# Early load of the second pair's biases, and zero masks made one step ahead instead of two

**Profiler page.** One profiled execution on the slowest core, in us unless ns is written; L12 is line 12 of the kernel. 1 busy time (PEld: TensorE's weight loads), 2 busy tenths in 40 slices (PEclk: granted clock), 3 DMA queues, 4 the chain that ended last, 5 costly groups with the idle time before them and its releaser, 6 DMA issues.

```text
span 2134.5 us, 37961 instructions
## 1 busy us (share of the span) xinstructions
PE 2087.7 (98%) x14639; PEld 1948.2 (91%) x14639; DVE 1871.9 (88%) x2521; ACT 1011.2 (47%) x1432; POOL 628.1 (29%) x633
## 2 busy tenths in 40 slices
PE   8999987999999999999999999999999999999997
PEld 8999976999999999999999999999999999999997
DVE  6999966999889888988889888988898889898898
ACT  4788842334443444344434444454444443444345
POOL 0444543325321332133222422142214321332101
PEclk9999999999999999999999999999999999999999
DMA  5545358886333332333223323233223322332220
GB/s 179 181 153 167 123 163 263 251 257 216 104 100 103 114 114 90 104 109 116 98 99 109 119 95 103 99 125 104 99 99 114 109 99 100 114 114 94 85 89 31
DMA packets 104454, 267.25 MB, mean 125 GB/s; under 512 B 12856, under 2 KB 51520, under 8 KB 103008
## 3 DMA queue, kind: packets, MB, share of 16 engines
q1 hardware_dynamic: 83344, 196.41, 27.0%
q0 software_dynamic: 20240, 67.78, 10.9%
q10 hardware_dynamic: 704, 0.79, 0.1%
HBM read 210.39 MB, written 37.77 MB: 116 GB/s over the span
## 4 chain that ended last, share of the span: by engine, by line
PE 77%; DVE 4%; DMA 3%; issue 2%; SPq 0%; ACT 0%; DVEq 0%; ACTq 0%; POOLq 0%
PE l_acc L1264 11%; PE l_acc L1266 10%; PE l_acc L1265 10%; PE l_score L1206 10%; PE l_score L1207 10%; PE l_score L1208 10%; PE l_extra L1208 5%; PE l_extra L1207 5%; PE l_extra L1206 5%; DMA bias_scratch<-l_bias_t 2%; DVE l_pt_lo L1430 1%; DVE l_ring L1563 1%; DMA bias_scratch<-bias_t 1%; SPq L1079 0%; DVE xt L1563 0%
## 5 line engine op out<-in xcount | busy, mean ns | idle before, releaser
L1264 PE MATMUL l_acc<-l_vp_hi,l_pt_hi 128*128 128x258 f32 x1984 | 561.4, 283 | 3.5 <-DVE l_pt_lo L1430 2.8
L1266 PE MATMUL l_acc<-l_vp_hi,l_pt_lo 128*128 128x258 f32 x1984 | 559.1, 282 | 0.0
L1265 PE MATMUL l_acc<-l_vp_lo,l_pt_hi 128*128 128x256 f32 x1984 | 558.3, 281 | 0.0
L1122 POOL TENSOR_TENSOR l_w_lo<-w_raw,l_w_hi 128x512 fp32r<-128x512 f32 x182 | 285.9, 1571 | 853.4 <-ACT l_w_hi L1310 852.8
L1330 ACT ACTIVATE l_ring<-l_ring 128x1024 f32<-128x1024 f32 x163 | 173.0, 1061 | 534.4 <-DVE l_ring L1563 534.4
L1264 PEld LDWEIGHTS l_acc<-l_vp_hi,l_pt_hi 128*128 128x128 f32 x1984 | 375.0, 189 | 7.7 <-DVE l_pt_lo L1430 3.0
L1265 PEld LDWEIGHTS l_acc<-l_vp_lo,l_pt_hi 128*128 128x128 f32 x1984 | 376.5, 190 | 3.3
L1266 PEld LDWEIGHTS l_acc<-l_vp_hi,l_pt_lo 128*128 128x128 f32 x1984 | 375.4, 189 | 0.0
L1330 ACT ACTIVATE xt<-xt 128x1024 f32<-128x1024 f32 x91 | 96.6, 1061 | 312.4 <-DVE xt L1563 312.4
L1563 DVE TENSOR_TENSOR l_ring<-l_ring,l_shift 128x1024 f32<-128x1024 f32 x163 | 218.8, 1343 | 0.6
L1206 PE MATMUL l_score<-qt_hi,kt_hi 128*128 128x512 f32 x512 | 203.6, 398 | 10.2 <-DVE l_ring L1500 7.1
(11 more groups left out here) (271 smaller groups left out, 4876.1 us busy)
## 6 DMA issues: line engine op xcount, KB each, us to landing
l_bias_t<-bias_scratch SPq DMA_DIRECT2D x149, 512.0 KB, 3.2
bias_t<-bias_scratch SPq DMA_DIRECT2D x75, 512.0 KB, 3.2
adj_n<-in_adj_dram SPq DMA_DIRECT2D x8, 2048.0 KB, 9.3
at_scratch<-l_raw SPq DMA_DIRECT2D x64, 256.0 KB, 2.4
w_raw<-in_L_gnn_Wv_dram POOLq DMA_DIRECT2D x64, 256.0 KB, 3.3
w_raw<-in_L_gnn_Wq_dram POOLq DMA_DIRECT2D x60, 256.0 KB, 3.3
w_raw<-in_L_gnn_Wk_dram POOLq DMA_DIRECT2D x56, 256.0 KB, 3.3
l_bias_t<-at_scratch SPq DMA_DIRECT2D x42, 256.0 KB, 3.5
```

The costliest lines, as they stand in the source:

```text
L1122: nc.gpsimd.tensor_tensor(lo, w_raw[w % 2][:], hi.bitcast(f32), ALU.subtract).then_inc(w_lo_pool, 1)
L1264: nc.tensor.matmul(o[:, 0:VW], pt_hi[p % 2][:, rc, rows], v_hi, start=first, stop=False)
L1265: nc.tensor.matmul(o[:, 0:D], pt_hi[p % 2][:, rc, rows], v_lo, start=False, stop=False)
L1266: return nc.tensor.matmul(o[:, 0:VW], pt_lo[p % 2][:, rc, rows], v_hi, start=False, stop=end)
```

**Starting point.**

| what | before |
|---|---|
| median of 3 runs (lowest, highest) | 2137.58 us (2134.73, 2137.83) |
| the profiled execution: its time, its span | 2136.28 us, 2134.5 us |
| TensorE busy in the span | 98% |
| VectorE busy | 88% |
| ScalarE busy | 47% |
| GpSimd busy | 29% |
| 300 to 320 us: TensorE busy, VectorE busy, DMA share | 14.27 of 20 us, 10.26 of 20 us, 0.95 |
| 440 to 460 us: the same | 20.00 of 20 us, 19.48 of 20 us, 0.87 |

**Task.**

```python
q = (x @ Wq).reshape(h, n, d)
k = (x @ Wk).reshape(h, n, d)
v = (x @ Wv).reshape(h, n, d)
a = jnp.einsum('hnd,hmd->hnm', q, k) * scale
a = a + spatial_encoding + edge_encoding      # both are adj
mask = spatial_encoding == 0.0
a = jnp.where(mask, -1000000.0, a)
a = jax.nn.softmax(a, axis=-1)
a = jnp.where(mask, 0.0, a)
out = jnp.einsum('hnm,hmd->hnd', a, v)
out = out.transpose(1, 0, 2).reshape(n, h * d)
return out @ Wout
```

**Change tried.** The buffer of the second pair's bias (`bias_t1`) and that of the third (`bias_t2`) now lie in memory that the first layer uses for its `weight` tiles. SyncE loads the second pair's bias at the end of the first layer. VectorE makes its mask first of all in the second layer, and the mask of every later pair `step + 1` right behind `add_bias(step)`; GpSimd issues `add_mask(1)` before its first splits of weights and `add_mask(step + 1)` in a step, where it was `step + 2`. At step 10 ScalarE does the extra items first, and at step 7 VectorE does them early.

```diff
+        weights_of = keep("weights_of", [P, 2 * RC * BANK])
+        bias_t1, bias_t2 = (weights_of[:, i * RC * BANK:(i + 1) * RC * BANK].rearrange("p (k q) -> p k q", q=BANK) for i in (1, 0))
...
-        weight = [sb(f"weight{i}", [P, 2, IB]) for i in range(RING)]
+        weight = [g["weights_of"][:, i * 2 * IB:(i + 1) * 2 * IB].rearrange("p (j i) -> p j i", j=2) for i in range(RING)]
...
                 sp.dma_start(head_raw[C + i], wq[:, :, i * D:(i + 1) * D]).then_inc(head_in[C + i], 16)
+            for r in range(RC):
+                sp.dma_start(g["bias_t1"][:].rearrange("p k (r i) -> p k r i", r=RC)[:, :, r, :], bias_v[1, 0][:, :, r, :]).then_inc(g["bias_second"], 16)
...
-            for p in range(1, BIAS):
+            for p in range(2, BIAS):
                 load(p)
...
+            add_mask(1)
             for w in range(2):
                 w_lo_half(w)
                 load_w(w + 2)
             for step in range(STEPS):
                 h, s = divmod(step, HS)
-                if step == 0:
-                    add_mask(1)
-                    add_mask(2)
                 for item in extras(step):
                     if item in ws and ws[item] + AHEAD < NW:
                         w_lo_half(ws[item] + AHEAD)
                         load_w(ws[item] + 2 * AHEAD)
-                if 0 < step < HS - 2:
-                    add_mask(step + 2)
+                if 0 < step < HS - 1:
+                    add_mask(step + 1)
...
+                if step == BEHIND:
+
+                    for item in extras(step):
+                        extra_hi(item)
+                        if item in ws:
+                            w_hi_half(ws[item] + AHEAD)
...
-                for item in extras(step):
+                for item in extras(step) if step != BEHIND else ():
                     extra_hi(item)
...
+            zero_mask(1)
             rows_lo(0)
...
-                early = extras(step)[:1] if step == LAG - 1 else []
+
+                early = [i for i in extras(step) if i[0] != "count"] if step == C - 1 else extras(step)[:1] if step == LAG - 1 else []
                 if step < PAIRS - 1:
                     add_bias(step)
+                    if 0 < step < HS - 1:
+                        zero_mask(step + 1)
                     for item in early:
                         extra_lo(item)
...
                 if step == 0:
-                    zero_mask(1)
                     out_weights_lo(0)
-                if step + 2 < HS:
-                    zero_mask(step + 2)
```

More of the change, by code:

```diff
@@ L60, in gnn_two_layers @@
         bias_t0 = keep("bias_t0", [P, RC, BANK])
+        weights_of = keep("weights_of", [P, 2 * RC * BANK])
+        bias_t1, bias_t2 = (weights_of[:, i * RC * BANK:(i + 1) * RC * BANK].rearrange("p (k q) -> p k q", q=BANK) for i in (1, 0))
         mask_t0 = keep("mask_t0", [P, RC, BANK], mybir.dt.bfloat16)
         mask_first, added_first = whole.enter_context(nc.semaphore("mask_first")), whole.enter_context(nc.semaphore("added_first"))
-        bias_first = whole.enter_context(nc.semaphore("bias_first"))
+        bias_first, bias_second = whole.enter_context(nc.semaphore("bias_first")), whole.enter_context(nc.semaphore("bias_second"))
         wo_first = whole.enter_context(nc.semaphore("wo_first"))
@@ L979, in layer1 @@
         wo_hi, wo_lo = sb("wo_hi", [P, KT, D], f32r), sb("wo_lo", [P, KT, D], f32r)
-        bias_t = [g["bias_t0"]] + [sb(f"bias_t{i}", [P, RC, BANK]) for i in range(1, BIAS)]
+        bias_t = [g["bias_t0"], g["bias_t1"], g["bias_t2"]]
         run = sb("run", [P, RC, BANK])
@@ L1032, in layer1 @@
         wo_in, wo_hi_done, wo_split = sem("wo_in"), sem("wo_hi_done"), sem("wo_split")
-        bias_in, bias_kept = [g["bias_first"]] + [sem(f"bias_in{i}") for i in range(1, BIAS)], [sem(f"bias_kept{i}") for i in range(BIAS)]
+        bias_in, bias_kept = [g["bias_first"], g["bias_second"]] + [sem(f"bias_in{i}") for i in range(2, BIAS)], [sem(f"bias_kept{i}") for i in range(BIAS)]
         masked, bias_added = sem("masked"), [g["added_first"]] + [sem(f"bias_added{i}") for i in range(1, BIAS)]
```

**Effect.** The edit cost 2.6% of the run time.

| what | before | after |
|---|---|---|
| median (lowest, highest) | 2137.70 us (2134.73, 2140.44), 4 runs | 2195.66 us (2193.03, 2196.04), 4 runs |
| ratio, 95% interval | | 1.0263 [1.0245, 1.0281] |
| span of the profiled execution | 2134.5 us | 2193.5 us |
| TensorE, VectorE busy | 98%, 88% | 96%, 85% |
| landing of the accumulating transfer, median | 4.7 us | 5.3 us |

A forecast was written before the change was run, and what follows sets the result against it. It took steps 1 to 10 to wait for transfers and steps 15 to 28 to be bound by full TensorE and VectorE. Terms -5 + 6 + 11 = +12 us, trimmed to +10, gave about 2148 us, between 2130 and 2163.

The forecast's parts named there:

- A new loop of one step: Second layer's first 32 pairs: mask p+1 made after addition p, so addition, mask, issue and transfer chain, 7.2 us a step.
- Its length: Addition 1.22, mask 0.68, issue about 0.6, transfer 4.7 us: 7.2 against 6.5 in steps 15 to 31, costing 11 us.
- GpSimd's order: Steps 1 to 10: GpSimd issues the accumulation behind its weight split; seven steps at 0.8 us each, 6 us more.
- The gain of 5 us at the start: The 4.98 us wait for the second pair's masked bias goes, its bias being loaded before the layer; partly lost at step 1.
- The other side: Spread-out transfers land in 3.9 us, loop 6.4 us, first ten steps gain 7 us, later lose nothing: 2128 us; faster 0.27.
- Nothing is made up later: Work delayed in the second layer's first 32 pairs is not recovered afterwards, because TensorE is busy to the end.
- the likeliest case, slower: Whole kernel slower than before, about 2148 us, chance 0.61, against same 0.12 and faster 0.27.

**Why the prediction was wrong in its size.**

**Main cause.** With the masks made one step ahead instead of two, the accumulating transfer lies between one addition of biases and the next. An addition can't begin until its own mask has been made behind the one before, and the transfer of that mask issued by GpSimd and landed. Where the issue follows the mask at once that is mostly about 8 us (in one step 1.83 + 0.57 + 5.57 = 7.97). Where a split of weights still holds GpSimd up, it is about 10 to 13 us, since GpSimd issues the transfer only after it has waited for ScalarE, split and issued a weight load. Steps 1 to 31 took 279.6 us, before 212.8. With two steps of lead put back and all else of the change kept, the kernel took 2136.01 us, a ratio of 1.0001 [0.9981, 1.0020] to the kernel before. With the lead left at one step and only the order on GpSimd turned round (accumulation ahead of the splits) it took 2155.52 us: about 40 of the 58 us belong to that order under the short lead, and 18 us to the loop itself. Of the 18, 13 went in a single run in which the transfer moved half of each mask (2142.39 us).

The order costs this much only under the short lead. With masks two steps ahead, made behind the addition, the time from the masks to the issues was 73.4 us in all, more than the 58.7 us of the changed kernel, and the kernel took 2143.95 us.

Point by point:

- *A new loop of one step (addition, mask, issue, transfer).* Right. In the changed kernel every addition from step 2 on follows its transfer by 4.5 to 7.4 us, and the four intervals between the additions of steps 15 to 19, without a late issue, are 7.4 to 8.0 us each.
- *Its length, 7.2 us a step, which for the steps from 15 on came to 11 us.* Too short, and the second term that was too small. The 4.7 us taken for the transfer were its median landing before. The trace before had longer ones where it counts, in the only two additions that waited for their transfer: 304.85 - 299.29 = 5.56 us in step 1 and 315.05 - 309.52 = 5.53 us in step 3, from the issue to the addition.

```profile
299.29 0.93 POOL L1163 DMA_DIRECT2D l_bias_t<-l_xh_raw  x1 [3.23 <-DVE l_xh_raw L1488]
304.85 1.23 DVE L1500 TENSOR_TENSOR l_ring<-l_score,l_bias_t 128x1024 f32<-128x1024 f32 x1 [4.98 <-DMA l_bias_t<-l_xh_raw]
...
309.52 0.93 POOL L1163 DMA_DIRECT2D bias_t<-wo_raw  x1 [2.80 <-DVE wo_raw L1488]
315.05 1.23 DVE L1500 TENSOR_TENSOR l_ring<-l_score,bias_t 128x1024 f32<-128x1024 f32 x1 [1.26 <-DMA bias_t<-wo_raw]
```

After, the median landing is 5.3 us and the step at 450 us shows 5.57 us from the issue to the addition. I also let the mask begin only after the whole addition (1.22 us, the trace has 1.14), which goes the other way. With the accumulation ahead of the splits, steps 15 to 28 went at 8.1 us each, before 6.5, and steps 15 to 31 took 25.7 us more than before (134.36 against 108.62), not 11. Some of that is given back elsewhere: the kernel as a whole is 18 us slower.

- *GpSimd's order (accumulation behind the split), 6 us: seven steps at 0.8 us, all among the first ten.* This is the step that failed: measured, it is worth 40 us. Moving the accumulation ahead of the splits took off 40 us, and the trace has the same sum, 58.7 against 17.8 us from the end of the masks to the issues. In the changed kernel 12 of 30 accumulations were issued 2.5 to 6.3 us behind their mask instead of 0.6 us: those of pairs 2, 4, 6, 8, 10, 12, 14, 20 and 27 to 30. Beyond the 0.6 us, the five in steps 1 to 9 cost 16 us, and the seven behind them, for which the sum had no term, 24 us. I had priced the 3.7 us from a split to the issue as mostly hidden. It is not hidden, because the split itself comes late: it waits for ScalarE's copy, that waits for TensorE's product of the same step, and the product stands behind the step's scores, which can't begin until the addition of the step before is done.

Step 3 of the changed kernel shows this path. Its scores began at 314.39 us, its product ended at 321.38, ScalarE's copy ran from 321.90 to 322.52, and the split began at 322.61, when the mask had been ready since 322.06:

```profile
314.15 0.38 PE L1227 MATMUL l_acc<-l_ones,wo_raw 128*128 128x2 bf16 x8 [8.71 <-DVE wo_raw L1497]
314.39 0.77 PE L1209 MATMUL l_score<-qt_hi,kt_hi 128*128 128x512 f32 x1
...
321.10 0.28 PE L1211 MATMUL l_extra<-l_xh_hi,l_w_lo 128*128 128x256 f32 x1
...
321.90 0.62 ACT L1313 CAST l_w_hi<-w_raw 128x512 fp32r<-128x512 f32 x1
```

The first row is TensorE's count of the mask of pair 3, and the profile puts its 8.71 us of idling down to that mask. The counting isn't what makes the wait long: the scores behind it need the addition of step 2, which ended at 313.50 us (312.27 + 1.23), 0.65 us before the count began. No run left the counting out. After the idle stretch the scores took 5.26 us, at the lower of TensorE's two clock levels, where those of the next step took 2.83, so 2.4 us of this step's delay may be the clock's; this was not tried by itself.

In the first 14 steps a long step and a short one alternate. In step 4 the split ran at 329.50 us, while VectorE still waited for its addition (333.12 us), so the next accumulation found GpSimd free and was issued 0.59 us behind its mask:

```profile
329.50 1.26 POOL L1127 TENSOR_TENSOR l_w_lo<-w_raw,l_w_hi 128x512 fp32r<-128x512 f32 x1 [2.85 <-ACT l_w_hi L1313]
...
335.53 0.86 POOL L1168 DMA_DIRECT2D weights_of<-wo_raw  x1 [3.36 <-DVE wo_raw L1497]
```

- *The gain of 5 us at the start.* It is in the trace of the changed kernel (steps 0 and 1 are 4.7 us apart, before 9.8). That it shortens the kernel is not shown: with two steps of lead put back and the early load kept, the median is that of the kernel before within 0.2%, about 4 us. In the profiled execution of that run the additions were 7.0 us earlier at step 1, 1.2 us at step 3 and 6.0 us at step 31, but its ten runs lie 16 us apart.
- *The other side (2128 us, if the transfers landed faster when spread out).* It did not happen. The DMA share fell from 0.91 to 0.72 at 320 to 340 us and from 0.87 to 0.72 at 440 to 460 us, and the accumulation landed later, not earlier.
- *Nothing is made up later.* Nearly right: of the loss, 2.7 us come back in the five steps behind step 31.

The direction was right and the likeliest case, slower, had 0.61; the range ended at 2163 us, 33 us short, because the term that turned out largest (40 us) stood in the sum with 6, and the next (26 us) with 11.

The Trainium skill says under "DMA: Bandwidth & Descriptors", section "SWDGE vs HWDGE vs iDMA", that a transfer that accumulates per element can be issued by GpSimd only. The trace of the changed kernel agrees as far as it goes: all 31 accumulations of the second layer's masks are issued there (GpSimd's L1168). All but the first stand in its program behind splits of weights, and moving them ahead of the splits took off the 40 us.

**What to carry to other kernels.**

A lead of one step hides only what fits between two uses, and what must fit includes the wait of the engine that issues the transfer. Before shortening a lead, write the new loop down from one use to the next and put into it, for the issuing engine, all instructions ahead of the issue in its program with what *they* wait for. Where a transfer has become the bound, issue it first and the slack work after it; here that one move was worth 40 us of 58, and keeping the lead of two steps all 58. For the transfer itself take, from the trace, the time from its issue to an instruction that waited for it, and not the median landing: here 5.5 us against 4.7.

**What the runs showed of the hardware.**

- The accumulating transfer of 128x1024 elements (512 KB, a bf16 mask added to fp32) landed in 4.7 us on the median before, with a DMA share of 0.74 to 0.95 in stretches of 20 us between 300 and 460 us, and in 5.3 us after, with 0.60 to 0.77. A plain store of the same 512 KB fell from 4.5 to 2.6 us. Less traffic on the whole did not shorten the accumulation. Which transfers run beside it changed as well, and what holds it was not tried.
- Half of its elements took 4.2 us instead of 5.2 us on the median.
- TensorE's granted clock was lower in stretches with much idling: 0.75 at 320 to 340 us in the changed kernel, before 0.91. Matmuls for the scores began 0.43 us apart after the idle 8.71 us (at 315 us) and 0.23 us apart at 323 us, the two levels of 1.2 and 2.4 GHz. What this adds to the loss was not measured by itself.
